# A slot's first gap on TensorE in another order, the recurrence's biases written by ScalarE, VectorE's list to match

## Chip, core and metric

The kernel runs on one core of one Trainium2 chip. The metric is the time of one execution on the device in microseconds (us); lower is better. The page of the profile shortens the engines' names: PE is TensorE, PEld its weight loads, DVE VectorE, ACT ScalarE, POOL GpSimd, SP the engine that issues the transfers.

## What is computed

The input x is 32 images of 128 channels and 32 x 32 pixels, in float32. Two layers follow one another:

```
x = x + L0_conv(ln_c(x))      # norm over batch, tanhshrink(w_in x + b_in) (256), then over the 1024 pixels:
                              #   h = tanh(w_ih inp + b_ih + b_hh + w_hh h)   (512), out = w_out h + b_out (128)
t = tokens(x)
t = t + L0_ffn(ln_t(t))       # router softmax, top 2 of 8 experts, each 128 x 128 with a bias
x = pixels(t)
x = x + L1_conv(ln_c(x))      # rows in sequence: relu(conv1d of 9 taps over (row + last output row) + bias)
t = tokens(x)
t = t + L1_ffn(ln_t(t))       # norm over all tokens of W t, then y = sigmoid(wx + V y) over the 1024 pixels
out = pixels(t)
```

Three parts are recurrences: one over the pixels (state 512 wide), one over the rows, and the last one over the pixels again, which can only begin when the statistics of all of `W t` are known.

## The kernel before

The kernel has three stretches. A prologue normalises x over its channels and keeps it in the on-chip memory. A pipelined loop of 270 slots does layer 0 and the convolution of layer 1. A last stretch does the last recurrence.

A **slot** works on groups of four pixels (128 tokens with the 32 images). Slot i does a different stage for each of several groups: stage z (input layer) for group i, rnn (the recurrence, four steps) for i-1, moe (output layer, router, experts) for i-2, put (combining the experts, norm) for i-3, conv for i-11, ln for i-13 and wx (the product with W, and its statistics) for i-14. `LAG` holds these distances. There are 256 groups, so all seven stages are on in slots 14 to 255, which makes 121 pairs of slots; slots come in pairs since the conv work and the statistics `WXS` are done once in two slots.

Each engine has its own list of instructions, written by hand and run strictly in order; they meet through semaphores alone. TensorE's list for a slot is: `step(0)`, the work of the first gap, `step(1)`, the second gap, `step(2)`, the third gap, `step(3)`, the fourth. A step is the product of the last state with `w_hh` (L827) and the input part of the next step (L815). After its step, ScalarE takes the tanh (L478, into `HTOK`), and VectorE transposes it into the state `H` (L620, function `state`); the gap's work on TensorE lies over that. The step accumulates in PSUM bank 0 or 1 on top of the biases `BG`, which VectorE copies there (function `bias`, L608) after the tanh that read the bank.

The work of the first gap is: the two matmuls of the input layer into `bZ` (L843, "z"), the experts' biases weighted by the gates (L848, `GTX` and `EB4`), and the four matmuls of the output layer (L857). The z matmuls wait for `wxs`: VectorE's statistics `WXS` (L726) of two earlier slots, which read the same bank. Those of the output layer wait for ScalarE's last copies of the slot before (`xl_sb` after L506, `lc_sb` after L516, which writes `LC`).

What the other engines do then: VectorE adds the output layer's result to x (`TC`, L631), computes `INP` (L637), transposes the state, and goes through the eight experts (L653 and L651) with the statistics of the ln stage between them (L662, then `MV3`, L667). GpSimd turns `MV3` into a reciprocal deviation (`R3`, L420), with which VectorE writes `LTOK` (L674). `ACC` and `ACC2` are summed at L671, and `MV2` (L680) are the statistics of the sum; GpSimd makes `R2` and `R1` of `MV2` and of the router's `MV1` (L425, L430), VectorE then the gates (L693 to L722). In the third gap, TensorE's transposing matmul of `TC` (L905) waits for `LTOK`, and the first expert matmul (L878) for the sum of L671.

Of the kernel before, what the change touches and what calls it, by code (L numbers as in the profile page):

```python
# [8 lines left out]
ALU = mybir.AluOpType  # L9
ACT = mybir.ActivationFunctionType  # L10

B, C, HH, WW = 32, 128, 32, 32
L = HH * WW
STEPS = 4
TOK = STEPS * B
# [3 lines left out]
RIN, RH = 256, 512  # L19
KI, KH = RIN // 128, RH // 128  # L20
NE = 8
# [25 lines left out]
def metaformer(nc, x, w_inT, b_in, w_ihT, b_ih, w_hhT, b_hh, w_outT, b_out, gamma0, beta0,  # L47
# [8 lines left out]
    with ctx:  # L56
        def sb(name, shape, dt=F32):
            return ctx.enter_context(nc.sbuf_tensor(name, shape, dt))
# [8 lines left out]
        Y = sb("Y", [128, B, WW])  # L67
        WHH = sb("WHH", [128, KH, RH])
        WIH = sb("WIH", [128, KI, RH])
        WIN = sb("WIN", [128, RIN])  # L70
        WINS = sb("WINS", [128, RIN])
        WOUT = sb("WOUT", [128, KH, C])

# [33 lines left out]
        TCH, TCL = (sb(n, [128, TOK], F32R) for n in ("TCH", "TCL"))  # L107
        ACC = sb("ACC", [128, C])
        ACC2 = sb("ACC2", [128, C])
        XLT = sb("XLT", [128, C])  # L110
        LTOK = sb("LTOK", [128, C])
        T3C = sb("T3C", [128, 2 * TOK])
        LC = sb("LC", [128, TOK])
# [26 lines left out]
        CEN = HTOK  # L140
        STAT0 = H[:, 0, :, :, :].rearrange("p k s b -> p (k s b)")[:, 0:64 * 6].rearrange("p (t s) -> p t s", s=6)
        FWS, FWST = T3C[:, 0:C], ACC
        XS = CI[:, :, :, :].rearrange("p a b w -> p (a b w)").rearrange("p (u n) -> p u n", u=4)
        XT = XR[:, :, :].rearrange("p a n -> p (a n)").rearrange("p (u n) -> p u n", u=4)
        EWRAW = Y[:, :, :].rearrange("p b w -> p (b w)")
# [303 lines left out]
        def _(act):  # L449
# [18 lines left out]
                nc.scalar.copy(XF[:, bass.ds((t & (CHUNKS - 1)) * 512, 512)], bank[4 + u][:, :]).then_inc(x_ready, 1)  # L468

            skewed(act, normed, evict, 3)  # L470

            def slot(i, s, on, nxt):
                g, o, n, q, l = i - 1, i - LAG["moe"], i - LAG["put"], i - LAG["conv"], i - LAG["ln"]

                def step(t):
                    if "rnn" in on:
                        act.wait_ge(pre_ready, STEPS * g + t + 1)
                        nc.scalar.activation(HTOK[:, :], bPRE[t % 2][:, 0:128], ACT.Tanh).then_inc(tanh_done, 1)  # L478
                step(0)
                if "put" in on:  # L480
                    act.wait_ge(acc_ps, n + 1)
                    act.wait_ge(t23_ps, n)
                    nc.scalar.copy(ACC[:, :], bT[:, 0:C]).then_inc(acc_sb, 1)  # L483
                if "z" in on:
                    act.wait_ge(z_ps, i + 1)
                    act.wait_ge(inp_ready, i)
                    for k in range(KI):
                        last = nc.scalar.activation(TH[:, k, :], bZ[:, k * TOK:(k + 1) * TOK], ACT.Tanh,
                                                    bias=ZB[:, k:k + 1])
                    last.then_inc(th_ready, 1)  # L490
                step(1)
                step(2)
                if "conv" in on and (s + LAG["conv"]) % 2 == 1:
                    act.wait_ge(conv_ps, (q >> 1) + 1)
                    nc.scalar.activation(Y[:, bass.ds(((q >> 1) & (PER_ROW // 2 - 1)) * 2 * IMGS, 2 * IMGS), :],
                                         bC[:, 0:2 * TOK].rearrange("p (b w) -> p b w", w=WW), ACT.Relu,
                                         bias=CB[:, 0:1]).then_inc(y_ready, 1)
                if "moe" in on:
                    act.wait_ge(mx_ready, o + 1)
                    nc.scalar.activation(EX[:, :], MX[:, 0:1], ACT.Exp, scale=-1.0, bias=MX[:, 1:2]).then_inc(e_ready, 1)  # L500
                step(3)
                if "put" in on:
                    act.wait_ge(t23_ps, n + 1)
                    nc.scalar.copy(X[:, :, bass.ds((n & (GROUPS - 1)) * STEPS, STEPS)].rearrange("p b s -> p s b"),
                                   bM[:, 256:256 + TOK].rearrange("p (s b) -> p s b", s=STEPS))
                    nc.scalar.copy(  # L506
                        CI[:, :, :, :].rearrange("p a b w -> p (a b) w")[
                            :, bass.ds(((n >> 3) & 1) * B, B), bass.ds((n & (PER_ROW - 1)) * STEPS, STEPS)
                        ].rearrange("p b s -> p s b"),
                        bM[:, 384:384 + TOK].rearrange("p (s b) -> p s b", s=STEPS)).then_inc(xl_sb, 1)  # L510
                if "ln" in on:
                    act.wait_ge(t5_ps, l + 1)
                    if "wx" in on:
                        act.wait_ge(wx_ps, l)
                        act.wait_ge(spilled, 16 * l)
                    nc.scalar.copy(LC[:, :], bM[:, 0:TOK]).then_inc(lc_sb, 1)  # L516
# [20 lines left out]
        def _(dve):  # L537
# [62 lines left out]
            nc.vector.tensor_tensor(ZB[:, :], bank[7][:, 0:KI], BIN[:, :], ALU.add).then_inc(zb_ready, 1)  # L600
            dve.wait_ge(consts, 13)
            dve.wait_ge(quad_ready, 1)
            dve.wait_ge(bias_in, 1)
            dve.wait_ge(pre_open, 1)

            def bias(t):

                nc.vector.tensor_copy(bPRE[t % 2][:, 0:128], BG[:, :]).then_inc(bias_ready, 1)  # L608

            for t in range(2):  # L610
                bias(t)

            def slot(i, s, on, nxt):
                g, o, n, l, w = i - 1, i - LAG["moe"], i - LAG["put"], i - LAG["ln"], i - LAG["wx"]

                def state(t):

                    if "rnn" in on:
                        dve.wait_ge(tanh_done, STEPS * g + t + 1)
                        nc.vector.transpose(H[:, 1 - s, :, t, :], HTOK[:, :].rearrange("p (k i) -> p k i", k=KH)  # L620
                                            ).then_inc(h_sb, 1)
                        bias(t)

                state(0)
                if "moe" in on:
# [5 lines left out]
                    nc.vector.scalar_tensor_tensor(  # L631
                        TC[:, :].rearrange("p (s b) -> p s b", s=STEPS), bM[:, 0:TOK].rearrange("p (s b) -> p s b", s=STEPS),
                        BOUT[:, 0:1], src.rearrange("p b s -> p s b"), ALU.add, ALU.add).then_inc(tc_ready, 1)
                if "z" in on:
                    dve.wait_ge(th_ready, i + 1)
                    for k in range(KI):
                        last = nc.vector.scalar_tensor_tensor(  # L637
                            INP[:, s, k, :], bZ[:, k * TOK:(k + 1) * TOK], ZB[:, k:k + 1], TH[:, k, :],
                            ALU.add, ALU.subtract)
                    last.then_inc(inp_ready, 1)  # L640
                state(1)

                def experts(es):

# [11 lines left out]
                if "put" in on:  # L656
                    dve.wait_ge(acc_sb, n + 1)
                    dve.wait_ge(moe_ps, n + 1)
                    experts(range(0, 3))
                if "ln" in on:  # L660
                    dve.wait_ge(t4_ps, l + 1)
                    nc.vector.bn_stats(ST3[:, :], bT[:, 256:256 + C]).then_inc(st3, 1)  # L662
                if "put" in on:
                    experts(range(3, 4))
                if "ln" in on:
                    wait_first(dve, st3, l + 1, dve_waits)
                    nc.vector.bn_aggr(MV3[:, :], ST3[:, :]).then_inc(mv3_ready, 1)  # L667
                if "put" in on:
                    experts(range(4, NE))
                    dve.wait_ge(comb, NE * n + NE)  # L670
                    nc.vector.tensor_tensor(ACC[:, :], ACC[:, :], ACC2[:, :], ALU.add).then_inc(comb_done, 1)  # L671
                if "ln" in on:
                    dve.wait_ge(r3_ready, l + 1)
                    nc.vector.tensor_scalar(LTOK[:, :], bT[:, 256:256 + C], MV3[:, 0:1], R3[:, 0:1],  # L674
                                            ALU.subtract, ALU.mult).then_inc(l_tok, 1)
                if "put" in on:
                    dve.wait_ge(comb_done, n + 1)
                    nc.vector.bn_stats(ST2[:, :], ACC[:, :]).then_inc(st2, 1)
                    wait_first(dve, st2, n + 1, dve_waits)
                    nc.vector.bn_aggr(MV2[:, :], ST2[:, :]).then_inc(mv2_ready, 1)  # L680
# [79 lines left out]
        def _(pe):  # L760
# [43 lines left out]
            def slot(i, s, on, nxt):  # L804
# [30 lines left out]
                        inputs(0, s)  # L835

                step(0)
                if "z" in on:
                    pe.wait_ge(xin_ready, i + 1)
                    if "wx" in on:  # L840
                        pe.wait_ge(wxs, w >> 1)
                    for k in range(KI):
                        last = mm(bZ[:, k * TOK:(k + 1) * TOK], WINS[:, k * 128:(k + 1) * 128], XIN[:, s, :],  # L843
                                  start=True, stop=True)
                    last.then_inc(z_ps, 1)
                if "put" in on:
                    pe.wait_ge(gt_sb, n + 1)
                    mm(bT[:, 0:C], GTX[:, :], EB4[:, :], start=False, stop=True, skip_group_check=True).then_inc(acc_ps, 1)  # L848
                if "moe" in on:
                    pe.wait_ge(h_sb, STEPS * (o + 1))  # L850
                    if "put" in on:
                        if not (isinstance(n, int) and n == 0):
                            pe.wait_ge(xl_sb, n)
                        if "ln" in on:
                            pe.wait_ge(lc_sb, l)
                    for k in range(KH):
                        last = mm(bM[:, 0:TOK], WOUT[:, k, :], H[:, s, k, :, :].rearrange("p s b -> p (s b)"),  # L857
                                  start=(k == 0), stop=(k == KH - 1))
                    last.then_inc(o_ps, 1)
                step(1)  # L860
                if "ln" in on:
                    if "put" in on:
# [162 lines left out]
```

## Time and profile before

| | |
|---|---|
| median of 3 executions | 4270.56 us (4266.59 to 4275.5) |
| the profiled execution: time, span | 4266.21 us, 4264.5 us |
| busy: PE, PEld, DVE, ACT, POOL | 94%, 75%, 62%, 27%, 32% |
| granted TensorE clock, mean | 0.987 |
| the steady part of the loop, 340 to 3420 us | granted clock 1.00 |
| last recurrence | from about 3600 us on |

The span is the time from the first to the last instruction in the profiled execution. Shares are of the whole span. Busy matmuls overlap: one starts before the modelled end of the one before, so a busy TensorE can still be slowed, and how far is best read from starts.

### The profile page before, as it was taken

The page shows a single profiled execution, that of the slowest core. Times are in us where ns is not written, and L with a number is a line of the kernel's source. Part 1 is how long each engine was busy: PE and PEld are TensorE (multiplying, and loading weights), DVE is VectorE, ACT ScalarE, POOL GpSimd, SP SyncE. Part 2 cuts the span into 40 slices and gives each one's busy share as a digit, 9 for nine tenths or more (in the row PEclk, how much of TensorE's full clock was granted, in tenths as well). Part 3 has the DMA queues.
Part 4 walks back from the last instruction along what each step waited for, and adds up shares of the span by engine and source line. Part 5 has one row for each costly group of instructions (what it writes and reads, how often), then busy time and mean ns, then how long its engine had stood idle before and what let it go on. Part 6 is the DMA issues. An engine that isn't in the chain of part 4 may idle for free.

```text
span 4264.5 us, 177778 instructions
## 1 busy us (share of the span) xinstructions
PE 3994.5 (94%) x64922; PEld 3204.4 (75%) x64922; DVE 2623.6 (62%) x11735; ACT 1146.0 (27%) x4290; POOL 1362.9 (32%) x3105
## 2 busy tenths in 40 slices
PE   5789999999999999999999999999999979999998
PEld 4578888888787888878878888788888865666665
DVE  7677777777777777777777777777777741111111
ACT  7422222222222222222222222222222212222222
POOL 5323333333333333333333333333333330000000
PEclk8899999999999999999999999999999988999999
DMA  4100000000000000000000000000000000211111
GB/s 153 47 7 11 10 10 10 10 10 10 10 10 10 10 10 10 10 10 10 10 10 10 10 10 10 10 14 10 10 10 10 5 20 21 64 39 44 44 44 49
DMA packets 218878, 87.90 MB, mean 21 GB/s; under 512 B 139952, under 2 KB 205904, under 8 KB 218704
## 3 DMA queue, kind: packets, MB, share of 16 engines
q1 hardware_dynamic: 215168, 83.91, 7.6%
q10 hardware_dynamic: 3664, 3.37, 0.2%
q8 instruction: 29, 0.48, 0.0%
q14 instruction: 17, 0.14, 0.0%
HBM read 53.70 MB, written 33.55 MB: 20 GB/s over the span
## 4 chain that ended last, share of the span: by engine, by line
PE 46%; DVE 32%; issue 12%; POOL 5%; DVEq 4%; ACT 0%; ACTq 0%; POOLq 0%
DVE ACC L653 9%; PE bank L966 7%; PE bank L953 7%; PE bank L827 7%; PE bank L857 5%; PE bank L878 4%; PE bank L843 4%; PE bank L949 4%; PE bank L815 3%; DVE INP L637 2%; DVE bank L608 2%; DVE LTOK L674 2%; POOL R L430 2%; DVE H L620 2%; DVE ACC L671 2%
## 5 line engine op out<-in xcount | busy, mean ns | idle before, releaser
L827 PE MATMUL bank<-WHH,H 128*32 128x128 f32 x32768 | 1107.7, 276 | 10.3 <-DVE H L620 10.3
L827 PEld LDWEIGHTS bank<-WHH,H 128*32 128x32 f32 x32768 | 832.7, 109 | 219.9 <-issue 93.0
L815 PE MATMUL bank<-WIH,INP 128*32 128x128 f32 x16384 | 635.7, 273 | 1.4 <-DVE INP L637 1.4
L478 ACT ACTIVATE HTOK<-bank 128x128 f32<-128x128 f32 x1024 | 278.7, 272 | 1035.5 <-PE bank L827 1034.7
L653 DVE SCALAR_TENSOR_TENSOR ACC<-bank,GR,ACC 128x128 f32<-128x128 f32 x1792 | 542.8, 340 | 0.6 <-ACT ACC L483 0.6
L966 PEld LDWEIGHTS bank<-Y,VT 128*128 128x128 f32 x2048 | 310.7, 189 | 251.1 <-ACT Y L528 251.1
L815 PEld LDWEIGHTS bank<-WIH,INP 128*32 128x32 f32 x16384 | 468.9, 110 | 1.8 <-DVE INP L637 1.7
L953 PE MATMUL bank<-INP 128*128 128x384 bf16 (+1 forms) x1546 | 456.1, 351 | 0.5 <-DVE ACC L739 0.5
L743 DVE TENSOR_SCALAR bank<-INP,SH 128x512 f32<-128x512 f32 x66 | 49.7, 754 | 617.2 <-ACT Y L528 616.0
L966 PE MATMUL bank<-Y,VT 128*128 128x32 f32 x2048 | 411.3, 283 | 0.9 <-ACT Y L528 0.9
L631 DVE SCALAR_TENSOR_TENSOR TC<-bank,BOUT,XR 128x128 f32<-128x128 f32 x256 | 116.0, 453 | 479.5 <-PE bank L857 479.5
L885 PE MATMUL bank<-CCL,CWH 128*128 128x256 f32 x1152 | 366.6, 318 | 1.6 <-POOL CCL L406 1.6
L885 PE MATMUL bank<-CCH,CWH 128*128 128x256 f32 x1152 | 360.6, 313 | 7.9 <-POOL CCH L404 7.9
L413 POOL CAST TCH<-TC 128x128 fp32r<-128x128 f32 x256 | 75.1, 293 | 852.2 <-DVE TC L631 849.6
L528 ACT ACTIVATE Y<-bank 128x32 f32<-128x32 f32 x1024 | 201.8, 197 | 516.5 <-PE bank L966 516.5
L885 PE MATMUL bank<-CCH,CWL 128*128 128x256 f32 x1152 | 340.2, 295 | 0.0
L620 DVE STREAM_TRANSPOSE H<-HTOK 128x128 f32<-128x128 f32 x1024 | 315.7, 308 | 23.5 <-ACT HTOK L478 12.4
L500 ACT ACTIVATE EX<-MX 128x1 f32<-128x1 f32 x256 | 75.5, 295 | 796.0 <-DVE MX L696 796.0
L843 PE MATMUL bank<-XIN,WINS 128*128 128x128 f32 x1024 | 182.5, 301 | 109.0 <-DVE WXS L726 109.0
L608 DVE COPY bank<-BG 128x128 f32<-128x128 f32 x1026 | 274.2, 267 | 1.5 <-PE bank L801 1.4
L857 PE MATMUL bank<-H,WOUT 128*128 128x128 f32 x2048 | 270.5, 275 | 0.0
L885 PEld LDWEIGHTS bank<-CCL,CWH 128*128 128x128 f32 x1152 | 222.8, 193 | 51.5 <-issue 48.8
(143 smaller groups left out, 7403.9 us busy)
## 6 DMA issues: line engine op xcount, KB each, us to landing
CI<-in_x SPq DMA_DIRECT2D x64, 256.0 KB, 2.8
XR<-in_x SPq DMA_DIRECT2D x32, 512.0 KB, 5.3
lt_rows<-LC SPq DMA_DIRECT2D x256, 64.0 KB, 1.6
XR<-lt_rows SPq DMA_DIRECT2D x32, 512.0 KB, 3.2
out<-X SPq DMA_DIRECT2D x8, 2048.0 KB, 8.7
WHH<-in_w_hhT ACTq DMA_DIRECT2D x1, 1024.0 KB
X<-in_conv_w ACTq DMA_DIRECT2D x1, 576.0 KB
WIH<-in_w_ihT ACTq DMA_DIRECT2D x1, 512.0 KB
```

The costliest lines, as they stand in the source:

```text
L478: nc.scalar.activation(HTOK[:, :], bPRE[t % 2][:, 0:128], ACT.Tanh).then_inc(tanh_done, 1)
L528: nc.scalar.activation(YS[:, w, :], bank[w // 16][:, (w % 16) * B:(w % 16 + 1) * B], ACT.Sigmoid).then_inc(y2, 1)
L608: nc.vector.tensor_copy(bPRE[t % 2][:, 0:128], BG[:, :]).then_inc(bias_ready, 1)
L620: nc.vector.transpose(H[:, 1 - s, :, t, :], HTOK[:, :].rearrange("p (k i) -> p k i", k=KH)).then_inc(h_sb, 1)
L653: ins = nc.vector.scalar_tensor_tensor(acc[:, :], src, GR[:, e:e + 1], acc[:, :], ALU.mult, ALU.add)
L815: mm(pre[B * j:B * j + B, 0:128].rearrange("p (k i) -> p k i", k=KH), INP[:, par, k, t * B:(t + 1) * B], of_group(WIH[:, k, :], j), start= ...
L827: last = mm(bPRE[t % 2][B * j:B * j + B, 0:128].rearrange("p (k i) -> p k i", k=KH), H[:, ph, k, pt, :], of_group(WHH[:, k, :], j), start= ...
L843: last = mm(bZ[:, k * TOK:(k + 1) * TOK], WINS[:, k * 128:(k + 1) * 128], XIN[:, s, :], start=True, stop=True)
L857: last = mm(bM[:, 0:TOK], WOUT[:, k, :], H[:, s, k, :, :].rearrange("p s b -> p (s b)"), start=(k == 0), stop=(k == KH - 1))
L885: last = mm(bC[:, 0:2 * TOK].rearrange("p (b w) -> p b w", w=WW), w4[:, at * C:(at + 1) * C], tok[:, :, at:at + WW], start=(k == 0), stop= ...
L953: return mm(to[:, 0:cols], ZERO[:, 0:128], ZERO[:, 0:cols], start=True, stop=True)
L966: mm(bank[w // 16][:, (w % 16) * B:(w % 16 + 1) * B], VT[:, :], YS[:, (w - 1) % WW, :], start=False, stop=True, skip_group_check=True).the ...
```

## The change

On TensorE the first gap's work is turned round: output layer, then the experts' biases, then the input layer. On ScalarE each tanh is followed by the copy of the biases to the bank it read, behind a wait for the tanh's own end; VectorE no longer does it. On VectorE four experts (not three, and after `TC`) come before the transpose of step 1, then `INP`, then the statistics of ln and the rest; `LTOK` stands ahead of the sum of `ACC` and `ACC2`. `WIN` and `XLT` lose their own storage and share that of `T3C` and `ACC2`.

```diff
 ScalarE, before the loop and in step(t):
+            act.wait_ge(bias_in, 1)
+            act.wait_ge(pre_open, 1)
+            def bias(t):
+                nc.scalar.copy(bPRE[t % 2][:, 0:128], BG[:, :]).then_inc(bias_ready, 1)
+            for t in range(2):
+                bias(t)
...
                         nc.scalar.activation(HTOK[:, :], bPRE[t % 2][:, 0:128], ACT.Tanh).then_inc(tanh_done, 1)
+                        act.wait_ge(tanh_done, STEPS * g + t + 1)
+                        bias(t)
 VectorE:
-            dve.wait_ge(bias_in, 1)
-            dve.wait_ge(pre_open, 1)
-            def bias(t):
-                nc.vector.tensor_copy(bPRE[t % 2][:, 0:128], BG[:, :]).then_inc(bias_ready, 1)
...
-                        bias(t)
-                if "z" in on:
-                    dve.wait_ge(th_ready, i + 1)
-                    ... (the two INP instructions)
-                state(1)
...
-                    experts(range(0, 3))
+                    experts(range(0, 4))
+                state(1)
+                if "z" in on:
+                    dve.wait_ge(th_ready, i + 1)
+                    ... (the two INP instructions)
...
-                    experts(range(3, 4))
+                    experts(range(4, 5))
...
-                    experts(range(4, NE))
-                    dve.wait_ge(comb, NE * n + NE)
-                    nc.vector.tensor_tensor(ACC[:, :], ACC[:, :], ACC2[:, :], ALU.add).then_inc(comb_done, 1)
+                    experts(range(5, NE))
                 if "ln" in on:
                     dve.wait_ge(r3_ready, l + 1)
                     nc.vector.tensor_scalar(LTOK[:, :], bT[:, 256:256 + C], MV3[:, 0:1], R3[:, 0:1],
                                             ALU.subtract, ALU.mult).then_inc(l_tok, 1)
+                if "put" in on:
+                    dve.wait_ge(comb, NE * n + NE)
+                    nc.vector.tensor_tensor(ACC[:, :], ACC[:, :], ACC2[:, :], ALU.add).then_inc(comb_done, 1)
 TensorE, between step(0) and step(1):
-                if "z" in on:
-                    pe.wait_ge(xin_ready, i + 1)
-                    if "wx" in on:
-                        pe.wait_ge(wxs, w >> 1)
-                    ... (the two matmuls into bZ)
-                if "put" in on:
-                    pe.wait_ge(gt_sb, n + 1)
-                    mm(bT[:, 0:C], GTX[:, :], EB4[:, :], ...).then_inc(acc_ps, 1)
                 if "moe" in on:
                     pe.wait_ge(h_sb, STEPS * (o + 1))
                     ... (waits for xl_sb and lc_sb, the four matmuls into bM)
                     last.then_inc(o_ps, 1)
+                if "put" in on:
+                    pe.wait_ge(gt_sb, n + 1)
+                    mm(bT[:, 0:C], GTX[:, :], EB4[:, :], ...).then_inc(acc_ps, 1)
+                if "z" in on:
+                    pe.wait_ge(xin_ready, i + 1)
+                    if "wx" in on:
+                        pe.wait_ge(wxs, w >> 1)
+                    ... (the two matmuls into bZ)
 Storage:
-        WIN = sb("WIN", [128, RIN])
+        WIN = T3C
-        XLT = sb("XLT", [128, C])
+        XLT = ACC2
```

TensorE, the first gap in a slot in which all stages are on. Before:

```order
L812 REGISTER_ALU
L815 MATMUL bank<-WIH,INP 32x128 x8
L839 REGISTER_ALU
L843 MATMUL bank<-XIN,WINS 128x128 x2
L848 MATMUL bank<-EB,GTX 128x128
L857 MATMUL bank<-H,WOUT 128x128 x4
L827 MATMUL bank<-WHH,H 32x128 x16
```

and in the changed kernel, whose lines are numbered some higher (L848 is the output layer, L853 the experts' biases, L859 the input layer):

```order
L817 MATMUL bank<-WIH,INP 32x128 x8
L848 MATMUL bank<-H,WOUT 128x128 x4
L853 MATMUL bank<-EB,GTX 128x128
L855 REGISTER_ALU
L859 MATMUL bank<-XIN,WINS 128x128 x2
L829 MATMUL bank<-WHH,H 32x128 x16
```

The matmuls into `bZ`, with their wait for `WXS`, moved from the head of the gap to its end, and the output layer to its head.

VectorE in the same kind of slot, from `TC` on. Before:

```order
L631 SCALAR_TENSOR_TENSOR TC<-bank,BOUT,XR 128x128
L635 REGISTER_ALU
L637 SCALAR_TENSOR_TENSOR INP<-bank,ZB,TH 128x128 x2
L619 REGISTER_ALU
L620 STREAM_TRANSPOSE H<-HTOK 128x4x32
L608 COPY bank<-BG 128x128
L653 SCALAR_TENSOR_TENSOR ACC<-bank,GR,ACC 128x128
L651 TENSOR_SCALAR ACC<-bank,GR 128x128
L649 ISA
L653 SCALAR_TENSOR_TENSOR ACC<-bank,GR,ACC 128x128
L661 REGISTER_ALU
L662 BN_STATS ST<-bank 128x6
```

and in the changed kernel (L632 writes `TC`, L646 and L644 are experts, L622 the transpose of the state, L657 `INP`):

```order
L632 SCALAR_TENSOR_TENSOR TC<-bank,BOUT,XR 128x128
L646 SCALAR_TENSOR_TENSOR ACC<-bank,GR,ACC 128x128
L644 TENSOR_SCALAR ACC<-bank,GR 128x128
L642 ISA
L646 SCALAR_TENSOR_TENSOR ACC<-bank,GR,ACC 128x128
L642 REGISTER_ALU
L646 SCALAR_TENSOR_TENSOR ACC<-bank,GR,ACC 128x128
L621 REGISTER_ALU
L622 STREAM_TRANSPOSE H<-HTOK 128x4x32
L655 REGISTER_ALU
L657 SCALAR_TENSOR_TENSOR INP<-bank,ZB,TH 128x128 x2
```

The copy of the biases left, and the transpose of step 1 and `INP` now stand behind four experts.

VectorE from the last expert to the transpose of step 2. Before:

```order
L653 SCALAR_TENSOR_TENSOR ACC<-bank,GR,ACC 128x128
L670 REGISTER_ALU
L671 TENSOR_TENSOR ACC<-ACC 128x128
L674 TENSOR_SCALAR LTOK<-bank,MV,R 128x128
L678 BN_STATS ST<-ACC 128x6
L680 BN_AGGR MV<-ST 128x2
L619 REGISTER_ALU
L620 STREAM_TRANSPOSE H<-HTOK 128x4x32
```

and in the changed kernel (L673 writes `LTOK`, L677 is the sum, L682 writes `MV2`):

```order
L646 SCALAR_TENSOR_TENSOR ACC<-bank,GR,ACC 128x128
L673 TENSOR_SCALAR LTOK<-bank,MV,R 128x128
L676 REGISTER_ALU
L677 TENSOR_TENSOR ACC<-ACC 128x128
L680 BN_STATS ST<-ACC 128x6
L682 BN_AGGR MV<-ST 128x2
L621 REGISTER_ALU
L622 STREAM_TRANSPOSE H<-HTOK 128x4x32
```

`LTOK` moved ahead of the sum; nothing stands between the sum and its statistics.

## Rows read from the trace of the kernel before

**Rows 1.** Waits in the steady stretch (340 to 3420 us): total, times, longest.
```profile
PE bank L843 <- DVE WXS L726: 109.0, 120, 1.1
```

**Rows 2.** Timeline of PE, two slots: start, us, what, [idle before <-releaser].
```profile
2007.58 1.08 PE L827 MATMUL bank<-WHH,H 128*32 128x128 f32 x32
...
2009.02 0.71 PE L843 MATMUL bank<-XIN,WINS 128*128 128x128 f32 x4
...
2009.80 1.06 PE L857 MATMUL bank<-H,WOUT 128*128 128x128 f32 x8
2010.78 1.08 PE L827 MATMUL bank<-WHH,H 128*32 128x128 f32 x32
...
2015.83 0.28 PE L885 MATMUL bank<-CCH,CWL 128*128 128x256 f32 x1
2015.95 0.50 PE L905 MATMUL bank<-IDRW,TC 128*128 128x136 f32 x2
...
2019.98 1.08 PE L827 MATMUL bank<-WHH,H 128*32 128x128 f32 x32
...
2022.40 0.71 PE L843 MATMUL bank<-XIN,WINS 128*128 128x128 f32 x4 [0.90 <-DVE WXS L726]
...
2024.16 1.08 PE L827 MATMUL bank<-WHH,H 128*32 128x128 f32 x32
...
2028.85 0.28 PE L885 MATMUL bank<-CCH,CWL 128*128 128x256 f32 x1
2029.34 0.50 PE L905 MATMUL bank<-IDRW,TC 128*128 128x136 f32 x2 [0.21 <-DVE LTOK L674]
...
2033.37 1.08 PE L827 MATMUL bank<-WHH,H 128*32 128x128 f32 x32
```

**Rows 3.** Timeline of DVE in the second of these slots, columns as in PE's.
```profile
2021.91 0.43 DVE L726 BATCH_NORM_STATS2 WXS<-bank 128x256 f32 x1 [0.24 <-issue]
...
2024.91 0.45 DVE L631 SCALAR_TENSOR_TENSOR TC<-bank,BOUT,XR 128x128 f32<-128x128 f32 x1 [1.98 <-PE bank L857]
2025.28 0.60 DVE L637 SCALAR_TENSOR_TENSOR INP<-bank,ZB,TH 128x128 f32<-128x128 f32 x2
...
2026.02 0.27 DVE L608 COPY bank<-BG 128x128 f32<-128x128 f32 x1
2026.20 0.33 DVE L653 SCALAR_TENSOR_TENSOR ACC<-bank,GR,ACC 128x128 f32<-128x128 f32 x1
...
2026.96 0.29 DVE L662 BATCH_NORM_STATS2 ST<-bank 128x6 f32<-128x128 f32 x1
...
2027.41 0.17 DVE L667 BATCH_NORM_AGGREGATE MV<-ST 128x2 f32<-128x6 f32 x1
...
2028.67 0.29 DVE L671 TENSOR_TENSOR ACC<-ACC 128x128 f32<-128x128 f32 x1
2028.88 0.41 DVE L674 TENSOR_SCALAR LTOK<-bank,MV,R 128x128 f32<-128x128 f32 x1
...
2029.64 0.18 DVE L680 BATCH_NORM_AGGREGATE MV<-ST 128x2 f32<-128x6 f32 x1 [0.15 <-DVE ST L678]
...
2033.00 0.31 DVE L620 STREAM_TRANSPOSE H<-HTOK 128x128 f32<-128x128 f32 x1
```

**Rows 4.** Timeline of ACT around the same slot.
```profile
2019.27 0.26 ACT L478 ACTIVATE HTOK<-bank 128x128 f32<-128x128 f32 x1
2020.23 0.39 ACT L504 COPY X<-bank 128x128 f32 x1 [0.71 <-PE bank L931]
...
2020.83 0.33 ACT L516 COPY LC<-bank 128x128 f32<-128x128 f32 x1
...
2025.31 0.28 ACT L478 ACTIVATE HTOK<-bank 128x128 f32<-128x128 f32 x1 [1.07 <-PE bank L827]
```

**Rows 5.** Timeline of POOL in the same slot.
```profile
2028.09 0.57 POOL L420 TENSOR_TENSOR R<-V,NHALF 128x1 f32<-128x1 f32 x1
```

**Rows 6.** Timeline of PE in the early slots.
```profile
204.79 0.50 PE L878 MATMUL bank<-EWH,TCH 128*128 128x512 f32 x1 [0.61 <-DVE ACC L671]
```

More of the change, by code:

```diff
@@ L602, in _ @@
             dve.wait_ge(quad_ready, 1)
-            dve.wait_ge(bias_in, 1)
-            dve.wait_ge(pre_open, 1)
-            def bias(t):
-                nc.vector.tensor_copy(bPRE[t % 2][:, 0:128], BG[:, :]).then_inc(bias_ready, 1)
-            for t in range(2):
-                bias(t)
             def slot(i, s, on, nxt):
@@ L621, in state @@
                                             ).then_inc(h_sb, 1)
-                        bias(t)
                 state(0)
@@ L633, in slot @@
                         BOUT[:, 0:1], src.rearrange("p b s -> p s b"), ALU.add, ALU.add).then_inc(tc_ready, 1)
-                if "z" in on:
-                    dve.wait_ge(th_ready, i + 1)
[L636 to L640, printed above, removed]
-                state(1)
                 def experts(es):
@@ L658, in slot @@
                     dve.wait_ge(moe_ps, n + 1)
-                    experts(range(0, 3))
+                    experts(range(0, 4))
+                state(1)
+                if "z" in on:
+                    dve.wait_ge(th_ready, i + 1)
+                    for k in range(KI):
+                        last = nc.vector.scalar_tensor_tensor(
+                            INP[:, s, k, :], bZ[:, k * TOK:(k + 1) * TOK], ZB[:, k:k + 1], TH[:, k, :],
+                            ALU.add, ALU.subtract)
+                    last.then_inc(inp_ready, 1)
                 if "ln" in on:
@@ L837, in slot @@
                 step(0)
-                if "z" in on:
-                    pe.wait_ge(xin_ready, i + 1)
-                    if "wx" in on:
-                        pe.wait_ge(wxs, w >> 1)
[L842 to L845, printed above, removed]
-                if "put" in on:
-                    pe.wait_ge(gt_sb, n + 1)
-                    mm(bT[:, 0:C], GTX[:, :], EB4[:, :], start=False, stop=True, skip_group_check=True).then_inc(acc_ps, 1)
                 if "moe" in on:
@@ L859, in slot @@
                     last.then_inc(o_ps, 1)
+                if "put" in on:
+                    pe.wait_ge(gt_sb, n + 1)
+                    mm(bT[:, 0:C], GTX[:, :], EB4[:, :], start=False, stop=True, skip_group_check=True).then_inc(acc_ps, 1)
+                if "z" in on:
+                    pe.wait_ge(xin_ready, i + 1)
+                    if "wx" in on:
+                        pe.wait_ge(wxs, w >> 1)
+                    for k in range(KI):
+                        last = mm(bZ[:, k * TOK:(k + 1) * TOK], WINS[:, k * 128:(k + 1) * 128], XIN[:, s, :],
+                                  start=True, stop=True)
+                    last.then_inc(z_ps, 1)
                 step(1)
```

## The prediction

> **What bounds the kernel now.** I read the page first: TensorE is busy 94% of the span, and nearly all of the rest of the time lies in the loop. I then asked who waits for whom in the steady stretch. TensorE has one large wait there: its input layer L843 for VectorE's statistics `WXS`, 120 times, once in each pair of slots, 109.0 us in all [rows 1]. Then I read two slots on TensorE from start to start, since the ends of matmuls overlap. I call the start of step 0 S and that of step 1 T, with numbers in us after them.
>
> The first slot runs from 2007.58 to 2019.98, 12.40 us, and the second from there to 2033.37, 13.39 us, so a pair takes 25.79 [rows 2]. In the first slot the z matmuls start at S+1.44, and T is S+3.20. In the second they start at S+2.42 and T is S+4.18: 0.98 us are lost to `WXS`, which ends at 2022.34 [rows 2, 3]. In the third gap, L905 starts 0.12 behind the last conv matmul in the first slot but 0.49 behind it in the second, where it waits for `LTOK`: 0.37 us are lost, of which the wait column shows 0.21 [rows 2]. In the first slot L905 starts just as that wait would end as well; there is no gap. So the two losses are 0.98 + 0.37 = 1.35 us in a pair, and they are all that TensorE can win: the rest of its starts follow each other.
>
> The losses come from one ring through VectorE: output layer, `TC`, `INP`, experts, `LTOK`, then TensorE's L905 and at the same time the norms on GpSimd, the gates and `WXS`. `TC` starts at T+0.75 [rows 2, 3], last in the gap's chain, though nothing needs the output layer to be last.
>
> **The change part by part.**
>
> *TensorE's first gap.* The output layer took 0.98 from its start to step 1 (2009.80 to 2010.78), and the other two the 0.78 before it [rows 2]. They are the same matmuls in another order, so T stays S+3.20 where nothing waits: estimated at no cost, with 0.05 either way for the changes of tile shape. The z matmuls, 0.71 long in all, now start no earlier than S+3.20-0.71 = S+2.49. `WXS` ended 2022.34 in the second slot, which is S+2.36 [rows 2, 3], and will be a little earlier without the bias copy. So the wait goes: **-0.98 us** a pair. What is late next on the z side is ScalarE's tanh of z, and `INP`, which nobody needs before step 3.
>
> The output layer's result comes 0.78 earlier less the 0.10 that the first matmuls of a gap take longer (the z matmuls, 0.71 long, against the 1.06 of twice as many [rows 2]). `TC` started 0.67 to 0.68 after its matmuls (2009.80+1.06 is T+0.08, and `TC` starts at T+0.75 in the second slot [rows 2, 3]; VectorE works out addresses in between). So `TC` will start at S+3.27 = T+0.07.
>
> *VectorE's order.* The next instruction followed `TC` by 0.37, and three experts took 0.76 (2026.20 to 2026.96) [rows 3], so four end their turn at T+0.07+0.37+1.02 = T+1.46. They also need ScalarE's copy of the experts' biases; those matmuls are done about when z starts, S+2.5, and a copy of 0.3 fits in well ahead of S+3.64, where the first expert comes. Tanh 1 starts at T+1.15 and ends at T+1.43 [rows 2, 4]. With 0.05 from engine to engine (`LTOK` ends at 2029.29, L905 starts at 2029.34 [rows 2, 3]) the transpose of step 1 is free to start at T+1.48, and the four experts are hidden behind the tanh for which VectorE waits. From `INP` to `MV3` it took 2.13 us before (2025.28 to 2027.41), of which the three experts were 0.76 and the bias copy 0.18 (2026.02 to 2026.20) [rows 3]. What is left, 1.19, is the work that now lies between transpose and `MV3`. `MV3` comes at T+2.67, where it was T+3.25.
>
> `R3` ends at 2028.66, 1.25 after `MV3` began [rows 3, 5], so `LTOK` can start 1.30 after `MV3`: T+3.97, before T+4.72. Here a new stall appears. Three experts fill only 0.09+0.76 of the 1.30, so VectorE idles 0.45 for GpSimd, with the sum, its statistics and the transpose of step 2 queued behind it. `LTOK` ends at T+4.38. L905 can start unhindered at T+5.17 in the first kind of slot and at T+4.69+0.12 = T+4.81 in the second [rows 2]. So its wait goes: **-0.37 us** a pair. After `LTOK`, `MV2` took 0.76 [rows 3]; the sum now stands between and its statistics wait for it, 0.29+0.15 more. `MV2` comes at T+5.17, before T+5.48.
>
> From `MV2` to the transpose of step 3 it was 3.36, and 0.37 more to step 0 (2033.00 to 2033.37) [rows 2, 3]. GpSimd's two reciprocals in a row hold this, and the change leaves them. So VectorE's ring allows the next S at T+8.90. TensorE alone would reach it at 4.03 after L905 (2029.34 to 2033.37 [rows 2]): T+9.20 in the first kind of slot, T+8.84 in the second. The ring takes back **+0.06 us** a pair in the second kind, and has 0.30 to spare in the first.
>
> *ScalarE's bias copies.* Four a slot, at about the 0.27 of VectorE's copy or of the tanh [rows 3, 4], behind a wait for the tanh's own write, which I put at the 0.15 that VectorE waits for its own ahead of `MV2` [rows 3]. They fall where ScalarE idled: the tightest is after tanh 3, which ends at 2019.53; wait and copy would end by 2019.95, and the copy into `X` starts at 2020.23 [rows 4]. Cover gone, each 0.1 us would push `LC`, whose end at 2021.16 is S+1.18 [rows 2, 4], against a need of the output layer at S+1.44: 0.2 us to spare. The banks are filled long before the next input part. VectorE gets back four times 0.18, off the path except as counted. Cost 0, and at worst 0.1 a slot.
>
> *Storage.* `WIN` and `XLT` in other tiles are in turn with their neighbours already and cost nothing; the two first bias copies move, some tenths of a us at most.
>
> The sum for 121 pairs: 121 x (0.98 + 0.37 - 0.06) = 156 us. In the early slots without conv and ln, L878 waits 0.61 for the sum at L671 [rows 6], since all eight experts stand behind the transpose of step 1; four of them now stand ahead. I take 0.6 for each of ten such slots, 6 us. The last slots have no z; I count nothing. From the profiled execution's 4266.2 us: 4266 - 156 - 6 = 4104. It lies 0.1% under the median of the runs shown, so **4105 us** will do for either.
>
> A page of the Trainium skill would stop short of this. "Perfetto Trace Analysis", Identifying the Most-Contended Engine, tells to improve the engine with the highest occupancy, and says that busy matmul time is not a good measure of how near the limit TensorE is, because pipelined instructions look smaller. By its Optimization Strategy one looks for the gaps on that engine. The gaps shown are 0.90 + 0.21 = 1.11 us a pair [rows 2], which would give 134 us and 4126; the starts give 1.35. The trace agrees with the page's caution, and so I go by starts.
>
> **The rivals.**
>
> *The ring binds more than worked out.* The stall for `R3` is followed by a chain without slack: a further 0.1 us in it costs 0.1 in the second kind of slot at once, and in the first only beyond 0.30. For it: nine handovers of 0.05 to 0.15 are added up here, and GpSimd's 1.25 for `R3` is as long as everything the reorder saves there. Against it: each came from this trace. With 0.2 more a pair it is 4129, with 0.4 4153. Chance 0.20.
>
> *Only the wait for `WXS` goes*, and L905 keeps its 0.37, since `LTOK` hangs on GpSimd and not on VectorE's order. For it: the new stall. Against it: `MV3` is 0.58 earlier. Then 4266 - 121 x 0.98 = 4148, with the early slots 4142. Chance 0.08.
>
> *Slower.* The output layer stands first now, so any lateness of ScalarE's `LC` stops TensorE at S+1.44 with nothing to put in. If a bias copy after tanh 3 delays `X`, `CI` and `LC` by d, the slot loses d - 0.2. The change loses from d = 0.2 + 1.35/2 = 0.87 on; with d = 1.0 it would be 4266 + 242 x 0.8 - 163 = 4297. A copy would have to take over 1.1 us where ScalarE's longest copy of the slot takes 0.39 and the idle time ahead of it is 0.71 [rows 4]. Chance 0.05, 0.02 of it with a d close to that point.
>
> *It does not do what it says*: `WXS` itself comes later, as VectorE's list is longer behind `LTOK`, and z waits at the end of the gap instead. `WXS` would have to come 0.3 us later; the ring puts it at or before its old place. Then 4266 - 45 - 6 = 4215. Chance 0.02.
>
> A larger gain than forecast, below 4090, needs something else to give; the starts on TensorE leave about 0.06 a pair, 7 us. Chance 0.02.
>
> **How the numbers follow.** The forecast, 4105 with 4093 to 4117 around it (0.05 on either side for T - S in each of 242 slots is 12 us), has 0.63. To hold 8 in 10 the range reaches over the ring's rival: 4088 to 4150. What a measurement of this kernel can tell is 0.2%, about 9 us. All cases but the slower one are faster by more than that, and of the slower one 0.02 lie within it: faster 0.95, within 0.2% 0.02, slower 0.03.
>
> **What the profile will show.** If right: no wait of the input layer for `WXS`; none of L905 for `LTOK`; pairs of 24.5 us from step 0 to step 0; a new wait of `LTOK` for GpSimd's `R3` of 0.4 to 0.5 us in each slot, over 100 us in all; `TC` starting before T+0.1; ScalarE's `LC` still ending before S+1.25. The forecast is wrong if step 0 waits for the transpose of step 3 by more than 0.1 us in every slot (the ring), if L848, the output layer now, shows a wait for ScalarE, or if T is later than S+3.25.

## The result, and the profile after

The changed kernel takes 4067.35 us (median of 4 executions, 4066.54 to 4068.33), the kernel before 4269.86 us in the same comparison: a ratio of 0.9524, with a 95% interval of 0.9508 to 0.9541. The forecast was 4105 us, with a range of 4088 to 4150. The direction was right; the gain was 202 us where 162 were forecast, and the time lies 21 us below the range.

The page of the changed kernel, its parts 1 and 4:

```profile
span 4066.0 us, 177778 instructions
PE 3938.3 (97%) x64922; PEld 3194.4 (79%) x64922; DVE 2471.7 (61%) x10709; ACT 1441.1 (35%) x5316; POOL 1364.2 (34%) x3105
...
PE 93%; DVE 3%; issue 2%; POOL 1%; ACT 1%; ACTq 0%; DVEq 0%; POOLq 0%
```

The last row is the chain of work that ended last. TensorE alone makes up 93% of it. VectorE's instructions have fallen by 1026, the bias copies, and ScalarE's have risen by as many.

Who waited for whom in the steady stretch (340 to 3220 us), in the columns of [rows 1]:

```profile
DVE LTOK L673 <- POOL R L420: 73.1, 238, 0.4
...
PEld bank L829 <- DVE H L622: 40.2, 238, 0.2
...
PEld bank L848 <- ACT LC L527: 23.4, 118, 0.2
```

No row of this view has a matmul of TensorE waiting for another engine; the wait for `WXS` of [rows 1] is gone. The two rows on weight loads, 0.2 us each, lie beside matmuls still running. The second is the nearest thing to the prediction's sign of being wrong, a wait of the output layer for ScalarE. It stands in one kind of slot only; in the other the same 0.2 us are put down to no engine, and both kinds have step 1 (T) at S+3.21, so it costs nothing. The new wait of `LTOK` is there, 0.31 us a time and 73 us in all, where 0.4 to 0.5 and over 100 were forecast.

Two slots on TensorE (L829 is a step, L848 the output layer, L859 the z matmuls, L907 the transposing matmul, L880 an expert's), to be held against [rows 2]. The first here, from 2001.96, is of the kind that began with the wait for `WXS`, the second is of the other kind:

```profile
2001.96 1.08 PE L829 MATMUL bank<-WHH,H 128*32 128x128 f32 x32
...
2003.41 1.16 PE L848 MATMUL bank<-H,WOUT 128*128 128x128 f32 x8
...
2004.63 0.61 PE L859 MATMUL bank<-XIN,WINS 128*128 128x128 f32 x4
2005.17 1.08 PE L829 MATMUL bank<-WHH,H 128*32 128x128 f32 x32
...
2009.98 0.40 PE L907 MATMUL bank<-IDRW,TC 128*128 128x136 f32 x2
2010.12 0.48 PE L880 MATMUL bank<-EWH,TCH 128*128 128x512 f32 x1
...
2013.88 1.08 PE L829 MATMUL bank<-WHH,H 128*32 128x128 f32 x32
...
2017.09 1.08 PE L829 MATMUL bank<-WHH,H 128*32 128x128 f32 x32
...
2022.25 0.40 PE L907 MATMUL bank<-IDRW,TC 128*128 128x136 f32 x2
2022.39 0.48 PE L880 MATMUL bank<-EWH,TCH 128*128 128x512 f32 x1
```

Steps 0 start at 2001.96 and 2013.88, steps 1 at 2005.17 and 2017.09, and the next step 0 at 2026.16. The pair takes 24.20 us, 1.59 less than the 25.79 of [rows 2], and 121 x 1.59 = 192 us of the 198.5 by which the span fell. Where the 1.59 came from: T is S+3.21 in both slots, so 0.98 came back in the first gap, less 0.01 in each slot. L907 starts at T+4.81 and T+5.16, as forecast, against T+5.18 and T+5.17: 0.38. What was not forecast stands behind it. From that matmul to the next step 0 it is 3.90 and 3.91 us, where [rows 2] have 4.03 twice. Most of this lies at its very start: the first expert matmul follows 0.14 behind it. In the kernel before it followed 0.25 behind, in both slots:

```profile
2015.95 0.50 PE L905 MATMUL bank<-IDRW,TC 128*128 128x136 f32 x2
2016.20 0.48 PE L878 MATMUL bank<-EWH,TCH 128*128 128x512 f32 x1
...
2029.34 0.50 PE L905 MATMUL bank<-IDRW,TC 128*128 128x136 f32 x2 [0.21 <-DVE LTOK L674]
2029.59 0.48 PE L878 MATMUL bank<-EWH,TCH 128*128 128x512 f32 x1
```

The weight loads say why. The same engine's loads in the kernel before, first in the slot whose L905 seemed not to wait, then in the other, and below them those of the changed kernel:

```profile
2015.71 0.19 PEld L885 LDWEIGHTS bank<-CCH,CWL 128*128 128x128 f32 x1
2015.95 0.30 PEld L905 LDWEIGHTS bank<-IDRW,TC 128*128 128x128 f32 x2
...
2028.73 0.19 PEld L885 LDWEIGHTS bank<-CCH,CWL 128*128 128x128 f32 x1
2029.34 0.30 PEld L905 LDWEIGHTS bank<-IDRW,TC 128*128 128x128 f32 x2 [0.41 <-DVE LTOK L674]
```

```profile
2009.75 0.19 PEld L887 LDWEIGHTS bank<-CCH,CWL 128*128 128x128 f32 x1
2009.87 0.30 PEld L907 LDWEIGHTS bank<-IDRW,TC 128*128 128x128 f32 x2
```

In the changed kernel the load starts 0.12 after the load before it, and its matmul 0.11 later, at 2009.98. In the kernel before the load had no earlier start than its matmul, 2015.95, 0.05 after `LTOK` ended at 2015.90 (2015.50 + 0.40). The wait for `LTOK` holds the load, not only the matmul, and the load no longer ran ahead under the matmul before. Had the load been free, it would have started at 2015.83 and 2028.85, 0.12 behind the load before it. So it was 0.12 and 0.49 late, and that is what came back at the first expert: it starts at T+4.95 and T+5.30 now, where it started at T+5.43 and T+5.42.

VectorE in the first of the two slots:

```profile
2005.25 0.47 DVE L632 SCALAR_TENSOR_TENSOR TC<-bank,BOUT,XR 128x128 f32<-128x128 f32 x1 [1.00 <-PE bank L848]
...
2006.66 0.32 DVE L622 STREAM_TRANSPOSE H<-HTOK 128x128 f32<-128x128 f32 x1
...
2007.83 0.18 DVE L668 BATCH_NORM_AGGREGATE MV<-ST 128x2 f32<-128x6 f32 x1
...
2009.12 0.41 DVE L673 TENSOR_SCALAR LTOK<-bank,MV,R 128x128 f32<-128x128 f32 x1 [0.31 <-POOL R L420]
...
2010.20 0.18 DVE L682 BATCH_NORM_AGGREGATE MV<-ST 128x2 f32<-128x6 f32 x1
...
2013.46 0.31 DVE L622 STREAM_TRANSPOSE H<-HTOK 128x128 f32<-128x128 f32 x1
```

From T = 2005.17: `TC` at T+0.08 (forecast 0.07), the transpose at T+1.49 (1.48), `MV3` at T+2.66 (2.67), `LTOK` at T+3.95 (3.97), `MV2` at T+5.03 (5.17), the transpose of step 3 at T+8.29 (8.53).

### The profile page after: what moved, and what is told of

The parts are those of the page before. It is cut to its first block, busy times and chain, and to the rows that moved or that the text cites. A ratio compares the mean times of both kernels' runs of the same rounds, so it can differ in the third digit from the quotient of the medians.

```text
span 4066.0 us, 177778 instructions
## 1 busy us (share of the span) xinstructions
PE 3938.3 (97%) x64922; PEld 3194.4 (79%) x64922; DVE 2471.7 (61%) x10709; ACT 1441.1 (35%) x5316; POOL 1364.2 (34%) x3105
## 4 chain that ended last, share of the span: by engine, by line
PE 93%; DVE 3%; issue 2%; POOL 1%; ACT 1%; ACTq 0%; DVEq 0%; POOLq 0%
PE bank L829 25%; PE bank L887 12%; PE bank L817 11%; PE bank L880 8%; PE bank L955 7%; PE bank L968 7%; PE bank L848 7%; PE bank L951 4%; PE bank L859 3%; PE bank L922 3%; PE bank L868 2%; PE bank L907 1%; PE bank L853 1%; DVE STX L560 1%; PE bank L929 1%
## 5 line engine op out<-in xcount | busy, mean ns | idle before, releaser
L829 PE MATMUL bank<-WHH,H 128*32 128x128 f32 x32768 | 1107.7, 276 | 8.7 <-DVE H L622 8.6
L829 PEld LDWEIGHTS bank<-WHH,H 128*32 128x32 f32 x32768 | 832.8, 109 | 216.1 <-issue 93.0
L646 DVE SCALAR_TENSOR_TENSOR ACC<-bank,GR,ACC 128x128 f32<-128x128 f32 x1792 | 549.2, 343 | 2.0 <-ACT ACC L494 1.4
L622 DVE STREAM_TRANSPOSE H<-HTOK 128x128 f32<-128x128 f32 x1024 | 316.3, 309 | 32.6 <-ACT HTOK L487 14.5
L632 DVE SCALAR_TENSOR_TENSOR TC<-bank,BOUT,XR 128x128 f32<-128x128 f32 x256 | 115.0, 449 | 312.9 <-PE bank L848 312.9
L848 PE MATMUL bank<-H,WOUT 128*128 128x128 f32 x2048 | 296.5, 288 | 1.0 <-ACT LC L527 0.9
L476 ACT COPY bank<-BG 128x128 f32<-128x128 f32 x1026 | 276.4, 269 | 45.1 <-PE bank L803 12.8
L848 PEld LDWEIGHTS bank<-H,WOUT 128*128 128x128 f32 x2048 | 247.8, 191 | 51.8 <-issue 27.1
```

The lines of the kernel that those rows point to most:

```text
L476: nc.scalar.copy(bPRE[t % 2][:, 0:128], BG[:, :]).then_inc(bias_ready, 1)
L646: ins = nc.vector.scalar_tensor_tensor(acc[:, :], src, GR[:, e:e + 1], acc[:, :], ALU.mult, ALU.add)
L829: last = mm(bPRE[t % 2][B * j:B * j + B, 0:128].rearrange("p (k i) -> p k i", k=KH), H[:, ph, k, pt, :], of_group(WHH[:, k, :], j), start= ...
```

## Experiments

The change has three parts: TensorE's order, VectorE's order, and the bias copies on ScalarE. Six kernels take the parts alone and in twos. All keep the storage of the changed kernel.

**TensorE's order alone.**

```diff
 (before, with)
+                if "moe" in on:  ... output layer, L857
+                if "put" in on:  ... experts' biases, L848
+                if "z" in on:    ... input layer, L843
```

> Only TensorE's first gap is turned round; the bias copies stay on VectorE, and VectorE keeps its old order. Theory in hand: the wait for WXS goes (0.98 us a pair), and the transpose of step 1 comes 0.16 earlier, since the output layer's result does, so L905 and step 0 come some 0.15 earlier in both kinds of slot; 4115 us. If VectorE's order were what carries the gain, this would stay above 4200 us.

Measured: 4116.57 us, ratio 0.9640 (0.9624 to 0.9656). This part brings 153 us by itself. The total is as worked out, the split isn't. By medians over the slots from 340 to 3210 us, the transposing matmul starts at T+5.01 in the slots that had the wait for `WXS`, 0.17 sooner, and its load is still held. In the others it starts only 0.02 sooner, but its load is free and brings the other 0.10. With the 0.98 of `WXS` this is 1.27 a pair, or 154 us.

**VectorE's order alone.**

```diff
 (before, with)
+ experts 0 to 3, state(1), INP, ST3, expert 4, MV3, experts 5 to 7, LTOK, sum
```

> Only VectorE's order is changed. Theory in hand: the four experts now wait for an output layer that still comes last, so the transpose of step 1 and all behind it come 0.3 to 0.5 us later in every slot; slower, about 4350 us. Rival: the order alone already removes the wait of L905; then 4220 us.

Measured: 4369.21 us, ratio 1.0232 (1.0215 to 1.0249): slower by 100 us. Step 1 (its start is T), the transposing matmul (L906 here) and the next step 0 of the slot with the `WXS` wait:

```profile
2022.86 1.08 PE L828 MATMUL bank<-WHH,H 128*32 128x128 f32 x32
...
2028.11 0.50 PE L906 MATMUL bank<-IDRW,TC 128*128 128x136 f32 x2 [0.28 <-DVE LTOK L672]
...
2032.47 0.75 PE L828 MATMUL bank<-WHH,H 128*32 128x128 f32 x20 [0.27 <-DVE H L620]
```

`LTOK` holds L906 to T+5.25 where it was T+5.18, and step 0 comes at T+9.61 where it was T+9.21, now with a wait of its own for the transposed state: `TC` still starts at T+0.75 there, and four experts go ahead of everything that the ring needs. The sum now stands behind `LTOK`, so `MV2` comes at T+5.87 (2028.73) where it was T+5.48, and the transpose of step 3 at T+9.24 (2032.10) where it was T+8.84. These 0.40 are what step 0 loses in each of 242 slots: 97 of the 100 us.

**Bias copies alone.**

```diff
 ScalarE, step(t):
+                        act.wait_ge(tanh_done, STEPS * g + t + 1)
+                        bias(t)
 VectorE, state(t):
-                        bias(t)
```

> Only the bias copies go to ScalarE. Theory in hand: VectorE's ring binds in this kernel, and four copies of 0.18 us less shorten it, by about 0.55 us a pair; 4204 us. The prediction counted these copies at nothing, which would be 4266 us here.

Measured: 4175.75 us, ratio 0.9782 (0.9766 to 0.9798). The gain is 94 us, against 66 expected. The wait for `WXS` halved (the matmuls' idle time, 340 to 3200 us):

```profile
PE bank L845 <- DVE WXS L728: 51.2, 115, 0.5
```

It fell from 0.90 a time to 0.45. The expectation gave 0.55 us a pair without a split, and the trace shows 0.78 (2002.62 to 2027.63 is 25.01): 0.46 from the wait for `WXS`, 0.19 from an earlier L907 in the same slot and 0.02 in the other, and 0.10 in that other slot from its load, which is free there. Three bias copies stand between `TC` and `WXS` on VectorE in the kernel before, 0.18 each, 0.54 together, which is near the 0.46. The load's 0.10, 12 us in all, was not in the expectation; how the rest of the 28 us splits is not shown.

**Without one part each.** TensorE's and VectorE's orders, with the bias copies on VectorE:

```diff
 (the changed kernel, with)
 VectorE, state(t):
+                        bias(t)
```

> The changed kernel with the bias copies back on VectorE. Theory in hand: the two waits stay away, but the ring has only about 0.05 us to spare in one kind of slot and 0.2 in the other, so it binds again by 0.3 us a pair; 4105 us. If the copies cost nothing on VectorE: 4067 us.

Measured: 4099.97 us, ratio 0.9600 (0.9584 to 0.9616). In one kind of slot step 0 waits again, for the transpose of the state:

```profile
2008.64 1.08 PE L828 MATMUL bank<-WHH,H 128*32 128x128 f32 x32
2011.30 0.97 PE L828 MATMUL bank<-WHH,H 128*32 128x128 f32 x28 [0.17 <-DVE H L620]
```

Step 3 to step 0 takes 2.66 us, against 2013.88 - 2011.45 = 2.43 in the changed kernel. That is 28 of the 33 us by which this kernel is slower than the changed one.

TensorE's order and the bias copies on ScalarE, VectorE's list in its old order:

```diff
 (the changed kernel, with VectorE's)
+ INP, state(1), experts 0 to 2, ST3, expert 3, MV3, experts 4 to 7, sum, LTOK
```

> The changed kernel with VectorE's old order. Theory in hand: LTOK ends at T+4.8 instead of T+4.4, just too late for the weight load of the transposing matmul in one kind of slot; 0.14 us a pair more, 4085 us. If VectorE's order is worth nothing: 4067 us; if it is what removes the wait of that matmul altogether: 4110 us and more.

Measured: 4089.7 us, ratio 0.9577 (0.9561 to 0.9593). The transposing matmul starts at T+4.82 in one kind of slot, only 0.01 late, and yet the first expert follows 0.25 behind it: the load is uncovered there. In the other kind it is 0.14. A pair takes 0.13 more than in the changed kernel, 16 of the 22 us.

VectorE's order and the bias copies, TensorE's gap in its old order:

```diff
 (the changed kernel, with TensorE's)
+ input layer, experts' biases, output layer
```

> The changed kernel with TensorE's old order. Theory in hand: VectorE's new order fits only an output layer that comes first; without it the ring is 0.2 us a slot longer than before and the wait for WXS stays: 4285 us, slightly slower than the kernel before. Rival: without the bias copies VectorE is fast enough; 4200 us.

Measured: 4257.31 us, ratio 0.9973 (0.9963 to 0.9984). A loss of 15 us was expected and a gain of 10 found; the sign is missed. The miss of 25 us is near the 28 by which the bias copies alone brought more than expected, but that it has the same cause was not tested. Neither the wait for `WXS` (0.60 a time) nor a wait for the state in step 0 (0.17) is gone.

**The weight load.** To tell an uncovered load from a late matmul, `LTOK` is put later in the changed kernel:

```diff
-  LTOK, sum, ST2, MV2
+  sum, ST2, MV2, LTOK
```

> The changed kernel with LTOK behind MV2 on VectorE, so that it ends near T+4.96 instead of T+4.36. Theory that an uncovered weight load costs 0.11 us: in one kind of slot the load of the transposing matmul (L907) waits from T+4.70 to T+5.01, in the other (T+5.04) it doesn't; the first expert matmul starts 0.25 us after that matmul in the first kind and 0.14 in the other, and the time is 4067 + 121 x 0.31 = 4105 us. Old step of the prediction, by starts of matmuls alone: 0.20 a pair, 4091 us, and the distance is 0.25 in both as in the kernel before.

Measured: 4102.13 us, ratio 0.9609 (0.9593 to 0.9625). TensorE in the two slots, each from its step 1 (T) on:

```profile
2000.76 1.08 PE L829 MATMUL bank<-WHH,H 128*32 128x128 f32 x32
...
2005.71 0.50 PE L907 MATMUL bank<-IDRW,TC 128*128 128x136 f32 x2
2005.96 0.48 PE L880 MATMUL bank<-EWH,TCH 128*128 128x512 f32 x1
...
2012.94 1.08 PE L829 MATMUL bank<-WHH,H 128*32 128x128 f32 x32
...
2018.10 0.40 PE L907 MATMUL bank<-IDRW,TC 128*128 128x136 f32 x2
2018.25 0.48 PE L880 MATMUL bank<-EWH,TCH 128*128 128x512 f32 x1
```

In the first slot the matmul starts at T+4.95, 0.14 late, and the expert 0.25 behind; in the second at T+5.16, on time, and the expert 0.15 behind. By starts of L907 alone the loss is 121 x 0.14 = 17 us; with 0.11 for the load it is 121 x 0.25 = 30. Measured are 35, nearer the 38 of the theory than the 24 of the old step. The profiled pair lies a little low: by medians over 340 to 3210 us the slots of the first kind take 0.28 us more than in the changed kernel, 34 us, and those of the other kind nothing. The load's cost is shown, and the load belongs to the wait.

**ScalarE in the way.**

```diff
 ScalarE, after tanh 3 and its bias copy:
+                            for k in range(4):
+                                ... nc.scalar.copy(SCR[:, :], BG[:, :]).then_inc(scr, 1)
```

> The changed kernel with four more copies (128x128 each) on ScalarE after each tanh 3 and its bias copy, to test the slower rival. They end about 1.2 us later than the bias copy, the copies into X, CI and LC come about 0.9 us later, and the output layer's matmuls at the head of the gap wait. By the rival's formula (delay less 0.2 us to spare) 0.7 us in each of 242 slots, 4235 us. If LC did not hold TensorE: 4067 us.

Measured: 4165.12 us, ratio 0.9757 (0.9741 to 0.9774): 98 us more than the changed kernel, and not 168. The wait of the output layer (L855 here), 340 to 3200 us:

```profile
PE bank L855 <- ACT LC L534: 72.9, 229, 0.4
```

In one slot (step 0 at 2008.58) the copy into `X` starts at S+0.78 instead of S+0.27, `LC` ends at S+1.66 instead of S+1.20, and the output layer starts at S+1.72 instead of S+1.45. The formula, delay less 0.2, gives 0.26 for a delay of 0.46 and 0.27 is measured; in the other kind of slot it is 0.50 for a delay of 0.53, more than the formula. The two slots give 0.77 a pair, 93 of the 98 us. My delay of 0.9 was wrong: ScalarE's idle time ahead of the copy into `X`, some 0.5 us, took up the rest.

**Two small edits of VectorE's list.** `LTOK` behind the sum again:

```diff
-  LTOK, sum
+  sum, LTOK
```

> The changed kernel with LTOK behind the sum of ACC and ACC2, as before the change. The sum moves into the time in which VectorE waited for GpSimd's R3, LTOK keeps its time, and MV2 comes about 0.3 us earlier. Theory in hand: TensorE bounds the kernel now, so nothing changes, 4067 us. Rival, the ring of VectorE still binds by some hundredths in one kind of slot: 4062 us or less.

Measured: 4069.82 us, ratio 0.9533 (0.9520 to 0.9546). And three experts ahead of the transpose of step 1:

```diff
-                    experts(range(0, 4))
+                    experts(range(0, 3))
```

> The changed kernel with three experts ahead of the transpose of step 1, not four, the other five behind. MV3 and LTOK keep their time, since the tanh of step 1 is what holds the transpose; one more expert lies in the wait for R3, which hides it (0.31 us idle against 0.26). Theory in hand: no change, 4067 us. If the fourth expert's place mattered, MV2 would come 0.2 us later and the ring bind: 4085 us.

Measured: 4066.15 us, ratio 0.9529 (0.9516 to 0.9542). Both ratios lie in the interval of the changed kernel: neither the place of `LTOK` next to the sum nor the fourth expert's matters. By medians over 340 to 3210 us a pair of slots takes 24.20 in both, to the hundredth as in the changed kernel, so TensorE sets the time there.

## Why the prediction was right or wrong

*The wait for `WXS`.* Right. 0.98 us a pair came back, by TensorE's order, and T stayed at S+3.2. TensorE's order alone gives 153 us, since the output layer's earlier end also drew the rest of the ring forward.

*L905's wait for `LTOK`.* The start came back as forecast, 0.37 and a hundredth. The step that failed is the sentence that the two losses "are all that TensorE can win: the rest of its starts follow each other", and with it the term 4.03 from L905 to the next step 0. It was read from a kernel in which that matmul's weight load always waited, in both kinds of slot. I took the slot without a gap in the wait column for an unhindered one, and it was not: its load began 0.05 after `LTOK` as well. Uncovered, the load costs 0.11, twice a pair. With it the sum is 0.98 + 0.37 + 0.22 = 1.57 of the 1.59 measured. The weight loads' own timeline would have shown it before: a load held for 0.12 us in the slot that showed nothing, and for 0.49 in the other.

*The ring takes back 0.06.* Wrong, though small: it takes back nothing. `MV2` came 0.14 sooner than worked out (its statistics started 0.32 after the sum did, not 0.44), and the way from `MV2` to the transpose of step 3 was 3.26 and not 3.36 in the slots where it could bind. I had held that GpSimd's two reciprocals set it, and in the kernel before `R1`'s start hung on `MV1`, which the bias copies had put late: GpSimd's work for `R1` (L428) started 0.95 after that for `R2` (L423) then, 0.20 behind the end of `MV1` at 2030.77, and starts 0.85 after it now, as soon as `R2` is done. So the ring would allow step 0 at T+8.29+0.37 = T+8.66, where forecast was T+8.90, and TensorE reaches it at T+8.71. Both terms together, 0.22 + 0.06 and two hundredths, are the missing 0.30 a pair, or 36 us. That this puts the sum of 4104 at 4068 is in part luck, as the early slots show.

*Cost of the bias copies.* Nothing that TensorE shows, as forecast. `LC` ends at S+1.20 in one kind of slot and at S+1.28 in the other (before: S+1.18 and S+1.19), so the sign "before S+1.25" is missed by 0.03, within the room that the output layer's start at S+1.45 leaves. But "off the path except as counted" sold short what their going means for VectorE: with them back there the time is 33 us longer, and they alone bring 94 us to the kernel before.

*VectorE's new order.* It hides behind the tanh as forecast and the stall for `R3` appeared, 0.31 and not 0.45: `LTOK` starts 1.29 after `MV3`, as worked out, but the forecast counted the three experts to the start of the last (0.76), and VectorE is busy with them to its end (0.87 from 2007.94). Taken out of the changed kernel it costs 22 us; put alone into the kernel before it costs 100. The gain of an order depends on who is late.

*The early slots.* The forecast's 6 us were mis-sized, and the error is hidden in the total. The stretch from the first z matmul to the first slot with all stages, and the last recurrence, before and after:

```profile
163.13:317.60 154.47, 136.95 (x2849) 111.56 (x2849) 103.79 (x465) 34.55 (x124) 37.96 (x94) 0.98 0.03 5
...
3533.50:4264.40 730.90, 718.88 (x4601) 461.96 (x4600) 108.80 (x128) 203.06 (x1025) 0.00 (x0) 0.99 0.14 45
```

```profile
162.28:307.81 145.53, 135.34 (x2850) 111.20 (x2849) 93.87 (x412) 49.76 (x178) 37.79 (x94) 0.98 0.03 6
...
3330.44:4065.90 735.46, 723.43 (x4601) 467.73 (x4601) 108.77 (x128) 203.06 (x1025) 0.00 (x0) 0.98 0.14 44
```

The first number behind the stretch is its length, the third from the end the granted clock of TensorE. The early slots gained 8.9 us and not 6: an early slot fell from 11.93 to 10.96 us, more than the 0.61 that it waited for the sum, and TensorE still waits in them for the state, 0.52 and 0.34 us before two steps of a slot. What comes ahead of them gained 0.9 us, and the slots from there to the last one 193.2. The last recurrence, which the change doesn't touch, took 4.6 us more in the profiled execution. In its first 17.5 us the granted clock was at the lower of its two levels all the time (0.50, which is 1.2 GHz), against a mean of 0.78 in the kernel before. The kernel with three experts ahead of the transpose, which has the same loop, went through that recurrence as fast as the kernel before (719.5 us from its first matmul to its last, 719.7 before, 724.2 in the changed kernel), so this isn't the change's doing; what sets it is open.

*The rivals.* The slower one has its mechanism but not its size: four more copies than the change has cost 98 us, so the one that it adds is far from deciding. The ring's rival came out on the other side. What came true is the case that the prediction gave a chance of 0.02, a time below 4090, for which "the starts on TensorE leave about 0.06 a pair": they left 0.30.

## What to carry to other kernels

When an engine's wait is costed from a trace, compare the distance to the next start behind the waiting instruction with one that is known not to wait; a matmul whose load is held pays for the load as well. TensorE's wait column doesn't show it: for L905 it had 0.21 where the loads' own column had 0.41 and the true loss was 0.48, and both columns were empty in the slot that lost 0.12. A slot that shows no gap may still be held to the hundredth by the same ring. And judge the parts of a reorder together: TensorE's order brought 153 us alone and VectorE's lost 100, yet in the whole the second is worth 22.

## What the runs showed of the hardware

A 128x128 float32 weight load that waited for another engine delayed what followed its matmul by 0.10 to 0.11 us beyond the matmul's own lateness: the first expert came 0.25 behind the transposing matmul, against 0.14 where the load was free. The 0.25 stand wherever the load began 0.05 after `LTOK`: in both kinds of slot before the change and with VectorE's order alone, and in one kind with TensorE's order alone, with the bias copies alone, without TensorE's order, without VectorE's order, and with `LTOK` behind `MV2`. In the changed kernel and the other four the load was never held. What TensorE lost was the load's own lateness, to a hundredth: by medians over 340 to 3210 us, loads late by 0.49, 0.29, 0.26, 0.13 and 0.12 (before, bias copies alone, `LTOK` behind `MV2`, before in the other kind, without VectorE's order) put the first expert 0.48, 0.29, 0.26, 0.12 and 0.12 later. A load only 0.02 late (without TensorE's order, the other kind) cost 0.01. ScalarE's copy of 128x128 into PSUM started 0.03 after the end of the tanh that it waits for (2001.07 + 0.26, then 2001.36), not the 0.15 that I had taken from VectorE's statistics.
